# A two-layer graph network on one core: four tiles of h and the s2 row moved ahead of the g and t products

## The chip, the cores and the metric

The kernel runs on one core of one Trainium2 chip. The metric is the device time of one execution in microseconds (us). The core has TensorE (PE, matrix products and transposes), VectorE (DVE), ScalarE (ACT), GpSimd (POOL) and SyncE (SP, which issues all the DMAs here). Each engine runs its own list of instructions strictly in the order in which the kernel writes it, and the lists meet only at semaphores.

## What is computed

There are 16 graphs of 512 nodes with 256 channels. Each goes through two layers, a graph attention layer and a relation layer that share the 512x512 adjacency matrix:

```python
h = relu(layernorm(x))                      # h0 in the kernel
h = h @ W                                   # h
e = leaky_relu(s1[:, None] + s2[None, :])   # s1 = h @ a1, s2 = h @ a2
att = softmax(e * adj, axis=2)
x = x + elu(att @ h + beta * h)
g = relu(layernorm(x))
q, k, v = g @ Wq.T, g @ Wk.T, g @ Wv.T
rel = adj.T * (q @ k.T)
x = x + (rel / norm(rel, axis=2)) @ v
```

All tensors are float32. A product keeps float32 accuracy by splitting each operand into a high part (fp32r) and the rest, and adding hi*hi, hi*lo and lo*hi. So between two products there is always the same pair of operations: ACT copies the high part out of PSUM (`upper_...`, tiles named `_hi`) and DVE subtracts it from the original (`lower_...`, tiles named `_lo`).

## The kernel before, in words

The program is a software pipeline over graphs. `run_steps` calls the `step` function of every engine for i = -1 to 16 with four graphs: `last` = i-1, `cur` = i, `nxt` = i+1 and `later` = i+2 (each `None` outside 0 to 15). In one step a graph in four different stages is worked on: `last` gets its output, `cur` goes through att @ h, the second layer norm and the products t, v and rel, `nxt` gets its h, its scores and its attention, and `later` gets its first layer norm. Steps 1 to 13 have all four graphs.

The order on each engine is written out by hand in its `step`. On PE (L780) a step is: transposes of att (`turn_att`) and of h0 (`turn_h0`), att @ h (`y_tile`, into ps_C), the output product of `last` (`out_product`, into ps_D), `h_tile(0)` and `h_tile(1)` of `nxt` (into ps_A), the transposes of g (`turn_g`, into ps_C), `h_tile(2)` and `h_tile(3)` (into ps_B), `t_product` (into ps_A, so it waits for `h_lo_done[0]`), `turn_s2` (four transposes that lay the row s2 of `nxt` out in ps_B; it waits for both `h_lo_done`), `v_product`, and `rel_product`. The fourth block of `rel_product` goes to the bank ps_D[:, 0], through which the scores z of tiles 1 and 3 also pass, and waits for `e_done[3]` (L774).

On the way from h to the attention, DVE copies the score columns (`copy_s`), ACT makes `h_hi`, DVE makes `h_lo`, PE turns s2, ACT computes z (`scores`, L337), DVE masks it and takes the row maximum (`masked_max`, L478), ACT takes the exponent (`exponent`, L343), DVE inverts the row sum and POOL scales (`scale_and_add_beta`, L246). ACT also writes h0 of the graph `later` (`normalise0`, L308, four activations, once POOL has its `bias0`), which PE needs at `turn_h0` of the following step; SP loads the next x only after it.

DVE writes the output of `last` (`output`, L543) when POOL has computed `inv_norm` (`inverse_norm`, L270, a power of -0.5), and only behind it come `copy_s(0)` and `lower_h(0)` of `nxt`.

PSUM is full: ps_A to ps_D are two banks each, and `attT_ps`, `h_ps`, `s2_ps`, `z_ps`, `rel_ps` and `norm_ps` (L121 to L126) are views of them.

Of the kernel before, what the change touches and what calls it, by code (L numbers as in the profile page):

```python
# [38 lines left out]
def build(nc, x, adj, W, a, beta, Wq, Wk, Wv, out):  # L39
# [4 lines left out]
    with ExitStack() as ctx:  # L44
# [168 lines left out]
        @block.gpsimd  # L213
        def _(pool):
            pool.memset(ident[:], 0.0).then_inc(zeroed, 1)
            pool.memset(ones[:], 1.0).then_inc(consts_made, 1)
            pool.memset(minus_half[:], -0.5).then_inc(consts_made, 1)
            pool.wait_ge(zeroed, 1)
            pool.affine_select(out=ident[:], in_=ident[:], compare_op=ALU.not_equal, fill=1.0, base=0,
                               pattern=[[-1, P]], channel_multiplier=1).then_inc(consts_made, 1)  # L220
            pool.wait_ge(consts_made, 3)

            def moments(mom, small, rstd, bias, tiles, mom_done, var_done, rstd_done, bias_done, normal_done, b):

                wait(pool, normal_done, b.before)
                pool.wait_ge(mom_done, b.now)
                pool.tensor_scalar(small[:, 0, tiles], mom[:, tiles, 1], 1.0, EPS, ALU.mult, ALU.add)
                pool.tensor_scalar(small[:, 1, tiles], mom[:, tiles, 0], -1.0, 0.0, ALU.mult,
                                   ALU.add).then_inc(var_done, 1)
                pool.wait_ge(var_done, b.now)  # L230
                pool.tensor_tensor(rstd[:, tiles], small[:, 0, tiles], minus_half[:, tiles],  # L231
                                   ALU.pow).then_inc(rstd_done, 1)
                pool.wait_ge(rstd_done, b.now)
                pool.tensor_tensor(bias[:, tiles], small[:, 1, tiles], rstd[:, tiles], ALU.mult).then_inc(bias_done, 1)  # L234

            def moments0(b):
                moments(mom0, small0, rstd0, bias0, slice(0, NT), mom0_done, var0_done, rstd0_done, bias0_done,
                        h0_done, b)

            def moments1(half, b):  # L240
                moments(mom1, small1, rstd1, bias1, two(half), mom1_done[half], var1_done[half],
                        rstd1_done[half], bias1_done[half], g_done[half], b)

            def scale_and_add_beta(t, b):
                pool.wait_ge(inv_done[t], b.now)
                pool.tensor_scalar(att[:, t, :], att[:, t, :], row_inv[:, t:t + 1], 1.0, ALU.mult,  # L246
                                   ALU.mult).then_inc(scaled[t], 1)
                pool.wait_ge(scaled[t], b.now)
                d = att[:, t, cols(t)]
                pool.tensor_tensor(d, d, beta_ident[:], ALU.add).then_inc(att_done[t], 1)  # L250

            def rel_low(t, b):
                pool.wait_ge(rel_hi_done[t], b.now)
                pool.tensor_tensor(rel_lo[:, t, :], rel[:, t, :], rel_hi[:, t, :].bitcast(F32),  # L254
                                   ALU.subtract).then_inc(rel_lo_done[t], 1)

            def sum_squares(b):
                wait(pool, norm_mm_done, b.before)
                for t in range(1, NT):
                    pool.wait_ge(squared[t], b.now)  # L260
                    if t > 1:
                        pool.wait_ge(sum_sq_done[t - 2], b.now)
                    else:
                        pool.wait_ge(squared[0], b.now)
                    pool.tensor_tensor(sum_sq[:], squares[:, 0, :] if t == 1 else sum_sq[:], squares[:, t, :],  # L265
                                       ALU.add).then_inc(sum_sq_done[t - 1], 1)

            def inverse_norm(b):
                pool.wait_ge(norm_copied, b.now)
                pool.tensor_tensor(inv_norm[:], norm_sq[:], minus_half[:], ALU.pow).then_inc(inv_norm_done, 1)  # L270

            def residual(b):
                wait(pool, out_added[1], b.before)
                pool.wait_ge(x1p_done[1], b.now)
                pool.tensor_scalar(x1[:], x1p[:], 1.0, -1.0, ALU.mult, ALU.add).then_inc(x1_done, 1)

            def step(last, cur, nxt, later):
                if last:
                    rel_low(2, last)
                    rel_low(3, last)  # L280
                    sum_squares(last)
                if cur:
                    moments1(0, cur)
                    moments1(1, cur)
                if later:
                    moments0(later)
                if last:
                    inverse_norm(last)
                if cur:
                    residual(cur)  # L290
                if nxt:
                    if nxt.index == 0:
                        pool.wait_ge(setup_done, 1)
                    for t in range(NT):
                        scale_and_add_beta(t, nxt)
                if cur:
                    rel_low(0, cur)
                    rel_low(1, cur)

            moments0(Graph(0))  # L300
            run_steps(B, step)

        @block.scalar
        def _(act):
# [72 lines left out]
            def step(last, cur, nxt, later):  # L377
# [24 lines left out]
                    normalise1(1, cur)  # L402
                if nxt:
                    upper_h(0, nxt)
                if cur:
                    upper_gT(0, cur)
                    upper_gT(1, cur)
                if nxt:
                    upper_h(1, nxt)
                if later:  # L410
                    normalise0(later)
                if cur:
                    upper_tT(0, cur)
                    upper_tT(1, cur)
                if nxt:
                    scores(0, nxt)
                    scores(1, nxt)
                if cur:
                    upper_v(0, cur)
                if nxt:  # L420
                    exponent(0, nxt)
                    scores(2, nxt)
                if cur:
                    upper_v(1, cur)
                if nxt:
                    exponent(1, nxt)
                    scores(3, nxt)
                    exponent(2, nxt)
                    exponent(3, nxt)
                if cur:  # L430
                    upper_rel(0, cur)
                    upper_rel(1, cur)
# [5 lines left out]
        def _(dve):  # L438
# [109 lines left out]
            def step(last, cur, nxt, later):  # L548
# [21 lines left out]
                if nxt:  # L570
                    copy_s(0, nxt)
                    lower_h(0, nxt)
                if cur:
                    lower_gT(0, cur)
                    lower_gT(1, cur)
                if nxt:
                    copy_s(1, nxt)
                    lower_h(1, nxt)
                if cur:
                    lower_tT(0, cur)  # L580
                    lower_tT(1, cur)
                if nxt:
                    if nxt.index == 0:
                        dve.wait_ge(adj_in, DMA)
# [1 line left out]
                    masked_max(1, nxt)  # L586
                    invert_sum(0, nxt)
                if cur:
                    lower_v(0, cur)
                if nxt:  # L590
                    masked_max(2, nxt)
                    invert_sum(1, nxt)
                if cur:
                    lower_v(1, cur)
                    rel_mask(0, cur)
                if nxt:
                    masked_max(3, nxt)
                    invert_sum(2, nxt)
                if cur:
                    rel_mask(1, cur)  # L600
                if nxt:
                    invert_sum(3, nxt)
                if cur:
                    rel_mask(2, cur)

            statistics0(Graph(0))
# [24 lines left out]
        def _(pe):  # L631
# [148 lines left out]
            def step(last, cur, nxt, later):  # L780
                if cur:
                    turn_att(0, cur)
                    turn_att(1, cur)
                if nxt:
                    turn_h0(nxt)
                if cur:
                    y_tile(0, cur)
                    turn_att(2, cur)
                    y_tile(1, cur)
                    turn_att(3, cur)  # L790
                    y_tile(2, cur)
                    y_tile(3, cur)
                if last:
                    out_product((0, 1), last)
                    norms(last, cur)
                    out_product((2, 3), last)
                if nxt:
                    if nxt.index == 0:
                        pe.wait_ge(setup_done, 1)
                    h_tile(0, nxt)  # L800
                    h_tile(1, nxt)
                if cur:
                    turn_g(cur)
                if nxt:
                    h_tile(2, nxt)
                    h_tile(3, nxt)
                if cur:
                    t_product(cur, nxt)
                if nxt:
                    turn_s2(nxt)  # L810
                if cur:
                    v_product(cur)
                    rel_product(cur, nxt)

# [22 lines left out]
```

## Time and profile before

| what | value |
|---|---|
| median of 3 runs | 570.38 us (569.13 to 574.38) |
| the profiled execution | 571.9 us, of which its span is 570.0 us |
| PE busy | 513.8 us (90%) |
| PEld (weight loads) | 473.4 us (83%) |
| DVE busy | 379.0 us (66%) |
| ACT busy | 354.5 us (62%) |
| POOL busy | 315.2 us (55%) |
| DMA | 49 GB/s mean |
| TensorE clock granted, mean | 0.981 of full |

The span is the time from the first to the last instruction of the profiled execution. The busy share of an engine is an average over the whole span; PE's matmuls are pipelined, each row's duration reaches some 0.1 to 0.2 us into the next, so where PE runs without a wait the distance between the starts of rows is the measure.

### The profile page before, as it was taken

The numbers are of one execution on the slowest core, as the hardware profiler recorded it, in microseconds if no ns is written. First come the engines' busy times: TensorE is split into PE (matmuls) and PEld (weight loads), VectorE is DVE, ScalarE is ACT, GpSimd is POOL, SyncE is SP. The second block draws the span as 40 slices with busy tenths as digits, with TensorE's granted clock in tenths as the row PEclk, the third lists the DMA queues.
The fourth block names the chain that finished last, engine by engine and source line by source line (L and its number), as shares of the span: only waits on it lengthen the run. The fifth ranks groups of instructions, "written<-read, shape, count | busy, mean of one in ns | idle before, by whom it ended". The sixth has DMA issues, their size and how long they took to land.

```text
span 570.0 us, 10393 instructions
## 1 busy us (share of the span) xinstructions
PE 513.8 (90%) x3610; PEld 473.4 (83%) x3610; DVE 379.0 (66%) x987; ACT 354.5 (62%) x705; POOL 315.2 (55%) x472
## 2 busy tenths in 40 slices
PE   3667999999899999989999999999989999999985
PEld 2566998979888797988889798888979888898975
DVE  2566767677586766758676775867677586767551
ACT  2265838576583857658385765839576583957541
POOL 1133763828376382837648283764828375473834
PEclk9778999999999999999999999999999999999998
DMA  7011121120202112020211202021120202011011
GB/s 248 9 39 41 34 70 42 39 74 6 80 29 74 39 38 75 4 77 32 73 40 40 74 5 88 21 74 39 38 75 22 85 7 75 2 38 37 2 39 37
DMA packets 27541, 27.92 MB, mean 49 GB/s; under 512 B 1378, under 2 KB 26978, under 8 KB 27490
## 3 DMA queue, kind: packets, MB, share of 16 engines
q1 hardware_dynamic: 27490, 27.27, 14.6%
q8 instruction: 29, 0.48, 0.3%
q14 instruction: 22, 0.18, 0.1%
HBM read 18.88 MB, written 8.39 MB: 48 GB/s over the span
## 4 chain that ended last, share of the span: by engine, by line
PE 32%; DVE 26%; ACT 14%; issue 7%; POOL 6%; DVEq 1%; ACTq 0%; POOLq 0%
PE ps_C L658 6%; PE ps_C L654 5%; PE ps_C L659 5%; ACT h L308 4%; DVE bn L441 4%; PE ps_A L672 4%; DVE y_out L543 4%; DVE e L478 3%; PE ps_D L654 3%; ACT h_hi L326 3%; DVE gT_lo L512 3%; ACT att L343 2%; PE ps_D L659 2%; PE ps_D L658 2%; POOL rstd L231 2%
## 5 line engine op out<-in xcount | busy, mean ns | idle before, releaser
L246 POOL TENSOR_SCALAR att<-att,row_inv 128x512 f32<-128x512 f32 x64 | 44.7, 698 | 148.0 <-DVE row_inv L487 147.9
L254 POOL TENSOR_TENSOR rel_lo<-rel,rel_hi 128x512 fp32r<-128x512 f32 x64 | 80.7, 1293 | 7.7 <-ACT rel_hi L371 7.5
L315 ACT ACTIVATE g<-x1p,bias,rstd 128x256 f32<-128x256 f32 x64 | 35.0, 593 | 54.3 <-POOL bias L234 54.3
L658 PE MATMUL ps_C<-h_lo,attT_hi 128*128 128x256 f32 x256 | 66.6, 293 | 0.0
L659 PE MATMUL ps_D<-v_hi,rel_lo 128*128 128x256 f32 x256 | 65.0, 286 | 0.0
L658 PE MATMUL ps_D<-v_lo,rel_hi 128*128 128x256 f32 x256 | 65.0, 286 | 0.0
L659 PE MATMUL ps_C<-h_hi,attT_lo 128*128 128x256 f32 x256 | 63.8, 281 | 0.0
L543 DVE SCALAR_TENSOR_TENSOR y_out<-ps_D,inv_norm,x 128x256 f32<-128x256 f32 x64 | 26.6, 477 | 47.3 <-POOL inv_norm L270 43.7
L343 ACT ACTIVATE att<-e,minus_max 128x512 f32<-128x512 f32 x64 | 46.2, 722 | 18.1 <-DVE minus_max L481 17.0
L491 DVE TENSOR_TENSOR attT_lo<-ps_A,attT_hi 128x512 fp32r<-128x512 f32 x64 | 42.6, 686 | 16.1 <-ACT attT_hi L348 16.1
L658 PEld LDWEIGHTS ps_C<-h_lo,attT_hi 128*128 128x128 f32 x256 | 48.1, 188 | 2.2
L659 PEld LDWEIGHTS ps_D<-v_hi,rel_lo 128*128 128x128 f32 x256 | 49.8, 195 | 0.0
L658 PEld LDWEIGHTS ps_D<-v_lo,rel_hi 128*128 128x128 f32 x256 | 49.7, 194 | 0.0
L659 PEld LDWEIGHTS ps_C<-h_hi,attT_lo 128*128 128x128 f32 x256 | 48.3, 189 | 0.0
L326 ACT ACTIVATE h_hi<-ps_A 128x512 fp32r<-128x512 f32 x16 | 9.5, 596 | 58.4 <-DVE s_sb L468 58.4
L654 PE MATMUL ps_C<-h_hi,attT_hi 128*128 128x256 f32 x256 | 44.8, 297 | 0.7 <-ACT attT_hi L348 0.7
L654 PE MATMUL ps_D<-v_hi,rel_hi 128*128 128x256 f32 x256 | 42.7, 289 | 3.0 <-POOL rel_lo L254 3.0
L265 POOL TENSOR_TENSOR sum_sq<-sum_sq,squares 128x512 f32<-128x512 f32 x32 | 41.4, 1292 | 4.6
L672 PE MATMUL ps_A<-ident,att 128*128 128x128 f32 x256 | 36.9, 277 | 4.7 <-POOL att L250 4.7
L743 PE MATMUL ps_A<-gT_hi,G_hi 128*128 128x512 f32 x64 | 27.0, 422 | 15.6 <-DVE h_lo L472 15.0
L231 POOL TENSOR_TENSOR rstd<-small,minus_half 128x2 f32<-128x2 f32 (+1 forms) x48 | 38.7, 807 | 4.0
L371 ACT ACTIVATE rel_hi<-rel 128x512 fp32r<-128x512 f32 x64 | 37.2, 624 | 3.7 <-DVE rel L529 3.7
(114 smaller groups left out, 1558.6 us busy)
## 6 DMA issues: line engine op xcount, KB each, us to landing
x_sb<-in_x SPq DMA_DIRECT2D x16, 512.0 KB, 3.5
x_res<-in_x SPq DMA_DIRECT2D x16, 512.0 KB, 3.4
out<-y_out SPq DMA_DIRECT2D x16, 512.0 KB, 3.0
adj_sb<-in_adj SPq DMA_DIRECT2D x1, 1024.0 KB, 7.4
w_stage<-in_L_gnn_W SPq DMA_DIRECT2D x1, 256.0 KB
w_stage<-in_L_gnn_Wq SPq DMA_DIRECT2D x1, 256.0 KB
w_stage<-in_L_gnn_Wk SPq DMA_DIRECT2D x1, 256.0 KB
w_stage<-in_L_gnn_Wv SPq DMA_DIRECT2D x1, 256.0 KB
```

Of the source, the lines that this page charges most:

```text
L231: pool.tensor_tensor(rstd[:, tiles], small[:, 0, tiles], minus_half[:, tiles], ALU.pow).then_inc(rstd_done, 1)
L246: pool.tensor_scalar(att[:, t, :], att[:, t, :], row_inv[:, t:t + 1], 1.0, ALU.mult, ALU.mult).then_inc(scaled[t], 1)
L254: pool.tensor_tensor(rel_lo[:, t, :], rel[:, t, :], rel_hi[:, t, :].bitcast(F32), ALU.subtract).then_inc(rel_lo_done[t], 1)
L265: pool.tensor_tensor(sum_sq[:], squares[:, 0, :] if t == 1 else sum_sq[:], squares[:, t, :], ALU.add).then_inc(sum_sq_done[t - 1], 1)
L343: act.activation(att[:, t, :], e[:, t, :], ACT.Exp, bias=minus_max[:, t:t + 1], accum_out=row_sum[:, t:t + 1]).then_inc(exp_done[t], 1)
L371: act.activation(rel_hi[:, t, :], rel[:, t, :], ACT.Copy).then_inc(rel_hi_done[t], 1)
L491: dve.tensor_tensor(attT_lo[:, :, cols(t)], attT_ps[t].rearrange("p (j n) -> p j n", j=NT), attT_hi[:, :, cols(t)].bitcast(F32), ALU.subtr ...
L543: ins = dve.scalar_tensor_tensor(out=y_out[:, t, :], in0=rows(ps_D, t), scalar=inv_norm[:, t:t + 1], in1=x1[:, t, :], op0=ALU.mult, op1=AL ...
L654: pe.matmul(dst, lhs[k][0], rhs[k][0], start=k == 0, stop=False)
L658: pe.matmul(dst, lhs[k][0], rhs[k][1], start=False, stop=False)
L659: mm = pe.matmul(dst, lhs[k][1], rhs[k][0], start=False, stop=k == n - 1)
L672: tr = pe.transpose(attT_ps[t][:, cols(j)], att[:, t, cols(j)], ident[:])
```

## The change

Nothing is added or removed; instructions change places on PE, DVE, ACT and POOL. No wait is edited, but each instruction takes its waits with it.

```diff
@@ PE, step @@
-                    h_tile(0, nxt)
-                    h_tile(1, nxt)
+                    for t in range(NT):
+                        h_tile(t, nxt)
                 if cur:
                     turn_g(cur)
                 if nxt:
-                    h_tile(2, nxt)
-                    h_tile(3, nxt)
+                    turn_s2(nxt)
                 if cur:
                     t_product(cur, nxt)
-                if nxt:
-                    turn_s2(nxt)
-                if cur:
                     v_product(cur)
@@ POOL, step @@
+                if last:
+                    inverse_norm(last)
                 if later:
                     moments0(later)
-                if last:
-                    inverse_norm(last)
@@ ACT, step @@
                     upper_h(0, nxt)
+                    upper_h(1, nxt)
                 if cur:
                     upper_gT(0, cur)
                     upper_gT(1, cur)
                 if nxt:
-                    upper_h(1, nxt)
+                    scores(0, nxt)
+                    scores(1, nxt)
+                    exponent(0, nxt)
+                if cur:
+                    upper_tT(0, cur)
+                    upper_tT(1, cur)
+                if nxt:
+                    scores(2, nxt)
+                    exponent(1, nxt)
+                    scores(3, nxt)
+                if cur:
+                    upper_v(0, cur)
+                if nxt:
+                    exponent(2, nxt)
+                if cur:
+                    upper_v(1, cur)
+                if nxt:
+                    exponent(3, nxt)
                 if later:
                     normalise0(later)
-                if cur:
-                    upper_tT(0, cur)
-                    upper_tT(1, cur)
-                if nxt:
-                    scores(0, nxt)
-                    scores(1, nxt)
...
@@ DVE, step @@
                     copy_s(0, nxt)
                     lower_h(0, nxt)
+                    copy_s(1, nxt)
+                    lower_h(1, nxt)
                 if cur:
                     lower_gT(0, cur)
                     lower_gT(1, cur)
-                if nxt:
-                    copy_s(1, nxt)
-                    lower_h(1, nxt)
-                if cur:
-                    lower_tT(0, cur)
-                    lower_tT(1, cur)
...
                     masked_max(1, nxt)
                     invert_sum(0, nxt)
                 if cur:
-                    lower_v(0, cur)
+                    lower_tT(0, cur)
+                    lower_tT(1, cur)
                 if nxt:
                     masked_max(2, nxt)
                     invert_sum(1, nxt)
                 if cur:
+                    lower_v(0, cur)
+                if nxt:
+                    masked_max(3, nxt)
+                    invert_sum(2, nxt)
+                if cur:
                     lower_v(1, cur)
                     rel_mask(0, cur)
                 if nxt:
-                    masked_max(3, nxt)
-                    invert_sum(2, nxt)
+                    invert_sum(3, nxt)
                 if cur:
                     rel_mask(1, cur)
```

PE, before, from the middle of a step: the end of `h_tile(1)` (ps_A), the transposes of g, and the begin of `h_tile(2)` (ps_B); then, further on, the end of `t_product`, the transposes of s2 (from s_sb) and the begin of `v_product`.

```order
L658 MATMUL ps_A<-W_ext_lo,h0T_hi 128x258
L659 MATMUL ps_A<-W_ext_hi,h0T_lo 128x258
L733 MATMUL ps_C<-ident,g 128x128 x8
L654 MATMUL ps_B<-W_ext_hi,h0T_hi 128x258 x2
L658 MATMUL ps_B<-W_ext_lo,h0T_hi 128x258
```

```order
L743 MATMUL ps_A<-gT_hi,G_hi 128x512
L744 MATMUL ps_A<-gT_hi,G_lo 128x512
L749 MATMUL ps_A<-gT_lo,G_hi 128x512 x4
L756 MATMUL ps_B<-ident,s_sb 128x128 x4
L654 MATMUL ps_C<-WvT_hi,gT_hi 128x256 x2
```

PE, of the change, the same part of a step: the end of `h_tile(3)`, the transposes of g and of s2, and the begin of `t_product` (line numbers are those of the changed kernel).

```order
L656 MATMUL ps_B<-W_ext_lo,h0T_hi 128x258
L657 MATMUL ps_B<-W_ext_hi,h0T_lo 128x258
L731 MATMUL ps_C<-ident,g 128x128 x8
L754 MATMUL ps_B<-ident,s_sb 128x128 x4
L741 MATMUL ps_A<-gT_hi,G_hi 128x512
L742 MATMUL ps_A<-gT_hi,G_lo 128x512
```

What moved: two tiles of h (12 matmuls) stand ahead of the transposes of g instead of behind them, and the four transposes of s2, with their wait for both `h_lo`, stand ahead of the twelve matmuls of `t_product`.

ACT, before, the second half of a step, from `upper_gT` to the last exponents (h0 is L308, z is L337, the exponent L343):

```order
L358 ACTIVATE gT_hi<-ps_C 128x512 x2
L326 ACTIVATE h_hi<-ps_B 128x512
L308 ACTIVATE h0<-x_sb,bias0,rstd0 128x256 x4
L362 ACTIVATE tT_hi<-ps_A 128x512 x2
L337 ACTIVATE ps_B<-ps_B,s_sb 128x512
L337 ACTIVATE ps_D<-ps_B,s_sb 128x512
L367 ACTIVATE v_hi<-ps_C 128x512
L343 ACTIVATE att,row_sum<-e,minus_max 128x512
```

ACT, of the change, from `upper_gT` to h0:

```order
L358 ACTIVATE gT_hi<-ps_C 128x512 x2
L337 ACTIVATE ps_B<-ps_B,s_sb 128x512
L337 ACTIVATE ps_D<-ps_B,s_sb 128x512
L343 ACTIVATE att,row_sum<-e,minus_max 128x512
L362 ACTIVATE tT_hi<-ps_A 128x512 x2
L337 ACTIVATE ps_B<-ps_B,s_sb 128x512
L343 ACTIVATE att,row_sum<-e,minus_max 128x512
L337 ACTIVATE ps_D<-ps_B,s_sb 128x512
L367 ACTIVATE v_hi<-ps_C 128x512
L343 ACTIVATE att,row_sum<-e,minus_max 128x512
L367 ACTIVATE v_hi<-ps_C 128x512
L343 ACTIVATE att,row_sum<-e,minus_max 128x512
```

What moved: the four activations of h0 went from ahead of `tT_hi` to behind the last exponent, and the first scores and the first exponent stand ahead of `tT_hi`.

POOL, before, where it makes the statistics of the graph `later` (small0 to bias0) and the inverse norms of `last`:

```order
L227 TENSOR_SCALAR small0<-mom0 128x4
L228 TENSOR_SCALAR small0<-mom0 128x4
L231 TENSOR_TENSOR rstd0<-small0,minus_half 128x4
L234 TENSOR_TENSOR bias0<-small0,rstd0 128x4
L270 TENSOR_TENSOR inv_norm<-norm_sq,minus_half 128x4
L275 TENSOR_SCALAR x1<-x1p 128x1024
```

POOL, of the change, at the same place:

```order
L270 TENSOR_TENSOR inv_norm<-norm_sq,minus_half 128x4
L227 TENSOR_SCALAR small0<-mom0 128x4
L228 TENSOR_SCALAR small0<-mom0 128x4
L231 TENSOR_TENSOR rstd0<-small0,minus_half 128x4
L234 TENSOR_TENSOR bias0<-small0,rstd0 128x4
L275 TENSOR_SCALAR x1<-x1p 128x1024
```

What moved: `inv_norm` stands ahead of the four instructions of `moments0`.

## Rows read from the trace of the kernel before

**Rows 1.** Waits of PE: engine, line waited for: us in total, times, longest

```profile
PE ps_A L743 <- DVE h_lo L472: 15.0, 13, 1.4
PE ps_D L654 <- DVE row_max L478: 9.9, 13, 1.1
```

**Rows 2.** One step: us, busy (instructions) of PE, PEld, DVE, ACT, POOL, clock, DMA, GB/s

```profile
279.07:312.14 33.07, 31.23 (x227) 28.81 (x226) 23.28 (x61) 21.96 (x44) 19.57 (x30) 1.00 0.15 49
```

**Rows 3.** Timeline of PE in that step: start, us, engine, line, operation [idle before <-releaser]

```profile
280.50 1.03 PE L733 MATMUL ps_C<-ident,g 128*128 128x128 f32 x8
...
282.71 0.28 PE L659 MATMUL ps_B<-W_ext_hi,h0T_lo 128*128 128x258 f32 x1
284.09 0.49 PE L743 MATMUL ps_A<-gT_hi,G_hi 128*128 128x512 f32 x1 [1.10 <-DVE h_lo L472]
...
286.99 0.60 PE L756 MATMUL ps_B<-ident,s_sb 128*128 128x128 f32 x4
287.35 0.48 PE L654 MATMUL ps_C<-WvT_hi,gT_hi 128*128 128x256 f32 x2
...
294.15 0.39 PE L659 MATMUL ps_D<-tT_hi,gT_lo 128*128 128x512 f32 x1
295.28 0.73 PE L654 MATMUL ps_D<-tT_hi,gT_hi 128*128 128x512 f32 x2 [0.74 <-DVE row_max L478]
...
296.77 1.03 PE L672 MATMUL ps_A<-ident,att 128*128 128x128 f32 x8
...
298.54 0.71 PE L654 MATMUL ps_C<-h_hi,attT_hi 128*128 128x256 f32 x4
299.17 0.38 PE L658 MATMUL ps_C<-h_lo,attT_hi 128*128 128x256 f32 x1
```

**Rows 4.** Timeline of DVE in that step

```profile
277.72 0.13 DVE L534 COPY norm_sq<-ps_C 128x4 f32<-128x4 f32 x1
280.96 1.66 DVE L543 SCALAR_TENSOR_TENSOR y_out<-ps_D,inv_norm,x 128x256 f32<-128x256 f32 x4 [3.11 <-POOL inv_norm L270]
282.53 0.15 DVE L468 COPY s_sb<-ps_A 128x4 f32<-128x4 f32 x1
283.35 0.69 DVE L472 TENSOR_TENSOR h_lo<-ps_A,h_hi 128x512 fp32r<-128x512 f32 x1 [0.67 <-ACT h_hi L326]
283.96 1.28 DVE L512 TENSOR_TENSOR gT_lo<-ps_C,gT_hi 128x512 fp32r<-128x512 f32 x2
...
294.54 0.68 DVE L478 CUSTOM_DVE_ANT_0 e<-ps_D,adj_sb 128x512 f32<-128x512 f32 x1
```

**Rows 5.** Timeline of POOL in that step

```profile
277.96 0.19 POOL L227 TENSOR_SCALAR small<-mom 128x4 f32<-128x4 f32 x1 [0.26 <-DVE mom L446]
...
279.74 1.01 POOL L270 TENSOR_TENSOR inv_norm<-norm_sq,minus_half 128x4 f32<-128x4 f32 x1
```

**Rows 6.** Timeline of ACT in that step

```profile
282.72 0.60 ACT L326 ACTIVATE h_hi<-ps_A 128x512 fp32r<-128x512 f32 x1 [3.89 <-DVE s_sb L468]
...
285.83 2.06 ACT L308 ACTIVATE h<-x_sb,bias,rstd 128x256 f32<-128x256 f32 x4
...
288.75 0.65 ACT L337 ACTIVATE ps_B<-ps_B,s_sb 128x512 f32<-128x512 f32 x1
...
290.59 0.72 ACT L343 ACTIVATE att<-e,minus_max 128x512 f32<-128x512 f32 x1
```

**Rows 7.** Timeline of ACT, exponent of tile 3 in step -1

```profile
34.14 0.73 ACT L343 ACTIVATE att<-e,minus_max 128x512 f32<-128x512 f32 x1 [0.23 <-DVE minus_max L481]
```

**Rows 8.** Timeline of PE, turn_h0 in step 0 and t_product in step 14

```profile
35.20 1.61 PE L681 MATMUL ps_B<-ident,h 128*128 128x128 f32 x8
...
514.43 0.40 PE L743 MATMUL ps_A<-gT_hi,G_hi 128*128 128x512 f32 x1
```

**Rows 9.** Two stretches of step 0, columns as in rows 2

```profile
44.00:50.00 6.00, 2.31 (x17) 1.71 (x16) 4.15 (x16) 2.80 (x6) 3.71 (x11) 1.00 0.27 87
50.00:53.40 3.40, 3.40 (x17) 3.21 (x16) 2.10 (x4) 1.52 (x3) 1.41 (x3) 0.50 0.00 0
```

More of the change, by code:

```diff
@@ L408, in step @@
                 if nxt:
-                    upper_h(1, nxt)
-                if later:
-                    normalise0(later)
+                    scores(0, nxt)
+                    scores(1, nxt)
+                    exponent(0, nxt)
                 if cur:
@@ L420, in step @@
                 if nxt:
-                    exponent(0, nxt)
-                    scores(2, nxt)
+                    exponent(2, nxt)
                 if cur:
@@ L425, in step @@
                 if nxt:
-                    exponent(1, nxt)
-                    scores(3, nxt)
-                    exponent(2, nxt)
                     exponent(3, nxt)
+                if later:
+                    normalise0(later)
                 if cur:
@@ L593, in step @@
                 if cur:
-                    lower_v(1, cur)
-                    rel_mask(0, cur)
+                    lower_v(0, cur)
                 if nxt:
@@ L599, in step @@
                 if cur:
-                    rel_mask(1, cur)
+                    lower_v(1, cur)
+                    rel_mask(0, cur)
                 if nxt:
@@ L603, in step @@
                 if cur:
+                    rel_mask(1, cur)
                     rel_mask(2, cur)
```

## The prediction

> **What bounds the kernel now.** I read the busy shares first: PE is busy 90% of the span, no other engine over 66%. The waits of PE come next [rows 1]: in the 13 steps that hold four graphs it waits twice, for h_lo ahead of t_product and for row_max ahead of the last block of rel_product. Then one such step in the table of windows [rows 2]: 33.07 us, PE busy 31.23 of them at a granted clock of 1.00. So PE's own work sets the pace, the clock is full, and only the two waits can be won. The timeline of PE [rows 3] gives their true size, since a row's modelled end lies behind the point where the next could have been issued. The last matmul of h_tile(3) starts at 282.71 and such matmuls follow each other by 0.12, so PE was free at 282.83 and started t_product at 284.09: 1.26 us. The third block of rel_product is issued up to 294.15 + 0.23 = 294.38 and the fourth starts at 295.28: 0.90 us. The first instruction after a pause takes about 0.1 longer each time (0.49 against 0.40 for a 512-column matmul [rows 3, 8]), so the two waits cost about 2.36 us of 33.07. A third, small one hides in y_tile(0): four matmuls from 298.54, then L658 at 299.17, 0.63 later where four times 0.12 is 0.48; it waits some 0.15 for attT_lo(0).
>
> **Why these waits are there.** The first: h_lo(0) is late because DVE writes y_out first, and y_out waits for inv_norm. norm_sq is in SBUF at 277.72 + 0.13 = 277.85 [rows 4], POOL takes up moments0 at 277.96 and comes to inv_norm at 279.74 [rows 5], and y_out starts at 280.96. The second: e of tile 3 is written at 294.54 [rows 4], since the scores start only at 288.75, behind h0, which holds ACT for 2.06 us from 285.83 [rows 6].
>
> **The change, first wait.** All in the clock of this step, in which h_tile(0) starts at 279.07, the begin of the window [rows 2].
> - POOL: inv_norm can start 0.15 after norm_sq, at 278.00. From its start to that of y_out it is 280.96 - 279.74 = 1.22, so y_out starts at 279.22 instead of 280.96. moments0 then ends about where inv_norm ended, and its only reader, h0, is now later too: that costs nothing.
> - PE: h_tile(0) and (1) take 280.50 - 279.07 = 1.43, so all four are through at 281.93; with turn_g PE is at 282.83 as before, the same work in another order.
> - DVE: y_out to copy_s(0) is 282.53 - 280.96 = 1.57, so copy_s(0) is at 280.79 (h_tile(1) is finished by then, 280.50 and a drain of 0.16). copy_s to h_lo is 283.35 - 282.53 = 0.82, h_lo to the next on DVE 0.61. So h_lo(0) is at 281.61, copy_s(1) at 282.22 (h_tile(3) drained at 282.09), h_lo(1) at 283.04, finished 0.69 later at 283.73, and 0.05 later, as in the row before, PE starts turn_s2: 283.78.
> - PE then waits from 282.83 to 283.78, which is 0.95 instead of 1.26. The four s2 transposes take 287.35 - 286.99 = 0.36 plus 0.1 after a pause: t_product at 284.24, v_product 284.24 + (286.99 - 284.09) - 0.1 = 287.04 instead of 287.35. **Gain 0.3 us**, not 1.26: the stall on h_lo(0) becomes one on h_lo(1), with turn_s2 as the waiting instruction and t_product queued behind it. gT_hi, which now stands behind h_hi(1) on ACT, is ready by about 283.6 and covered.
>
> **Second wait.** z can be computed from 284.5, 4.2 us sooner than 288.75. By durations [rows 6], ACT reaches the end of v_hi(0) after four scores of 0.65, two exponents of 0.72, two tT_hi and a v_hi of 0.60: 5.8 us, at 290.3. DVE still needs v_lo(0), 0.69, and e(3), 0.68 and 0.08 for the accumulator: e_done[3] at 291.8. PE wants it at 294.38 - 0.31 = 294.07, so 2.2 us are in hand. **Gain 0.90 + 0.1 = 1.0 us.** lower_tT moves behind two masked_max on DVE, but tT_hi no longer waits for h0: tT_lo(1) ends at about 288.8, and rel_product wants it at 289.9.
>
> **What is late next: h0 and attT.** From 284.5 the exponents end after 2.6 + 2.9 + 2.4 = 7.9 us, with hand-overs at 292.6. h0 follows until 292.6 + 2.06 = 294.7. PE now reaches turn_att at 296.77 - 1.3 = 295.5 and turn_h0 0.87 later at 296.3: 1.6 us in hand, so h0 costs nothing there. But rel_hi(0) to (2) stand between h0 and attT_hi(0): 294.7 + three times 0.55 is 296.3, attT_hi(0) to 296.9, attT_lo(0) to 297.6, and y_tile(0) wants it at 298.54 - 1.3 + 0.48 = 297.7. That just fits, with 0.1 in hand. If it fits the old 0.15 wait goes too; I count 0.1. A step gains **0.3 + 1.0 + 0.1 = 1.4 us**, thirteen steps 18.2 us. POOL's rel_lo no longer waits behind late att tiles, so nothing gets later there. SP issues the next load of x only behind h0, so that moves back with it; its reader, statistics0, stands behind all of att @ h in the following step.
>
> **The ends.** In step -1 no products cover h0. The last exponent ends at 34.14 + 0.73 + 0.1 [rows 7], h0 follows until about 36.7 to 37.0, and turn_h0 of step 0, which ran at 35.20 [rows 8], waits for it: a loss of **1.5 us**. Step 0: before, PE waited for g and then ran 3.4 us at half clock, 1.2 GHz, after being busy only 2.31 of 6.00 us [rows 9]; now h_tile(2) and (3) fill a wait, but the h_lo(1) chain follows. Between a gain of 1.5 (no half clock) and a loss of 1.3 (half clock longer), I take a gain of 0.4. Step 14 has no `later`: no moments0 delayed y_out, and t_product started at 514.43 [rows 8] without a wait. There the new wait is a pure loss, (284.24 - 282.83) - 0.37 = 1.0, half of it given back since h0 no longer keeps anything and attT_hi(0) of step 15 comes sooner: **0.5 us** lost. Ends together: a loss of 1.6.
>
> **Sum.** -18.2 + 1.6 = -16.6 us. The profiled execution took 571.9 us (span 570.0), 1.5 above the median of 570.38; off its own time 555.3, off the median 553.8 us.
>
> **The rivals.**
> - *h0 as cork.* All hangs on ACT's queue: exponents, h0, rel_hi, attT_hi in one line. If the exponents end 1.2 us later than walked (DVE is late with e behind v_lo), attT_lo(0) is 1.1 late for y_tile(0), a step gains 0.3, and the time is 570.38 - 3.9 + 1.6 = 568.1. For it: only 0.1 us in hand. Against: durations in the walk overlap by up to 0.1 each in the rows, and the hand-overs were counted.
> - *Only the first part works*, since rel_product meets another wait in place of e_done[3] (out_added or tT_lo): 13 x 0.3 - 1.6 = 2.3 gained, 568.1. Against: y_out is earlier and tT_lo has 1.1 us in hand.
> - *Slower.* turn_s2 ahead of t_product puts y_out, two copies and two h_lo in one chain before PE's big product. If y_out isn't earlier (norm_sq reaching POOL only once it has taken up moments0, by the table a matter of 0.1 us), the chain ends at 283.78 + 1.74 = 285.52, PE waits 2.7 us, and the step is longer by 1.74 - 1.4 = 0.34: 13 x 0.34 + 1.6 = 6.0, so 576.4 us. It turns to a loss once h_lo(1) is over 1.4 us later than walked. Against: on POOL inv_norm no longer has anything of this kind in front.
> - *The clock.* From 281.93 to 284.24 PE would do nothing but transposes and wait, longer than at any place before in such a step. A fall of the clock as in step 0 doubles 3.4 us of work there to cost 1.7 a step [rows 9]: 13 x (1.7 - 1.4) + 1.6 = 5.5, so 575.9 us. Against: the step before held a wait of 1.26 at 1.00 throughout [rows 2]. Beside it stands the Trainium skill, TensorE: Matmul & The Clock Gate, Part 4: PE-mode transpose, which says that the full clock does not engage for work in transpose mode. By that rule this rival would be likely; no row here isolates a stretch of transposes of that length, and the 16 transposes in a row from 296.77 lie inside the stretch that was granted 1.00.
>
> **How the numbers follow.** A change of under 1% is about what a measurement of this kernel can't tell from none; the bounds are 564.7 and 576.1 us. The forecast has 0.80. Its bounds: a step gains between 1.1 (no front gain, attT just late) and 1.7 (a chain of hand-overs shorter by 0.3), the ends lose between 1.0 and 3.4 (half clock longer): from -21.1 to -10.9, that is 549.3 to 559.5. The cork has 0.07, only the first part 0.05, the slower chain 0.04 and the clock 0.04. The range of 549 to 560 leaves these four out. Faster by over 1%: 0.80 and part of the cork, 0.82; slower by over 1%: half of the last two, 0.04; within 1% the rest, 0.14.
>
> **What the profile would show.** PE's wait for row_max gone; its wait at L743 replaced by one at turn_s2 for h_lo, of about 0.9 us, in 14 steps; y_out starting 0.2 us after h_tile(0), with DVE's wait for inv_norm down from 3.1 to about 1.4; h0 on ACT behind the exponents, ending ahead of turn_h0; no wait of y_tile(0) for attT; a step of 31.7 us at a clock of 1.00; one wait of about 1.5 us for h0 in step 0. A wait at turn_s2 of over 2 us, a wait of y_tile(0) over 0.3 us in each step or a clock under 1.00 there would prove me wrong.

## The result, and the profile after

The changed kernel takes 555.17 us (median of 4 runs, 553.54 to 556.15), the kernel before 572.01 us in the same job (569.13 to 574.38): a ratio of 0.970, 95% interval 0.965 to 0.976. The forecast was 553.8 us, range 549 to 560.

| what | before | after |
|---|---|---|
| profiled execution | 571.9 us | 554.7 us |
| its span | 570.0 us | 552.8 us |
| PE busy | 513.8 us (90%) | 508.5 us (92%) |
| DVE, ACT, POOL busy | 66%, 62%, 55% | 69%, 65%, 57% |
| TensorE clock granted, mean | 0.981 | 0.975 |

The waits of PE between 66 and 490 us of the changed kernel (line waited for: us in total, times, longest) are a single group, where before there were two [rows 1]:

```profile
PE ps_B L754 <- DVE h_lo L472: 11.5, 13, 1.2
```

The wait for the last row maximum is gone, the one for h_lo(0) has become one for h_lo(1) at turn_s2. The same stretch of PE's timeline as in [rows 3], changed kernel:

```profile
272.35 0.40 PE L652 MATMUL ps_A<-W_ext_hi,h0T_hi 128*128 128x258 f32 x2
...
275.24 1.04 PE L731 MATMUL ps_C<-ident,g 128*128 128x128 f32 x8
277.10 0.62 PE L754 MATMUL ps_B<-ident,s_sb 128*128 128x128 f32 x4 [0.83 <-DVE h_lo L472]
277.48 0.48 PE L741 MATMUL ps_A<-gT_hi,G_hi 128*128 128x512 f32 x1
...
280.36 0.40 PE L652 MATMUL ps_C<-WvT_hi,gT_hi 128*128 128x256 f32 x2
...
287.31 0.61 PE L652 MATMUL ps_D<-tT_hi,gT_hi 128*128 128x512 f32 x2
288.67 1.03 PE L670 MATMUL ps_A<-ident,att 128*128 128x128 f32 x8
...
290.33 0.73 PE L652 MATMUL ps_C<-h_hi,attT_hi 128*128 128x256 f32 x4
...
291.97 0.60 PE L670 MATMUL ps_A<-ident,att 128*128 128x128 f32 x4
```

Read from h_tile(0) at 272.35, as the forecast was read from 279.07: turn_s2 comes 4.75 us later (forecast 4.71), v_product 8.01 (7.97), turn_att 16.32 (16.4; before 17.70), and the fourth block of rel_product has no wait. The chain ahead of turn_s2 on the other engines, the answer to [rows 4] and [rows 5]:

```profile
271.00 0.13 DVE L534 COPY norm_sq<-ps_C 128x4 f32<-128x4 f32 x1
272.44 1.66 DVE L543 SCALAR_TENSOR_TENSOR y_out<-ps_D,inv_norm,x 128x256 f32<-128x256 f32 x4 [1.30 <-POOL inv_norm L270]
274.01 0.15 DVE L468 COPY s_sb<-ps_A 128x4 f32<-128x4 f32 x1
274.83 0.69 DVE L472 TENSOR_TENSOR h_lo<-ps_A,h_hi 128x512 fp32r<-128x512 f32 x1 [0.67 <-ACT h_hi L326]
275.44 0.16 DVE L468 COPY s_sb<-ps_B 128x4 f32<-128x4 f32 x1
276.26 0.69 DVE L472 TENSOR_TENSOR h_lo<-ps_B,h_hi 128x512 fp32r<-128x512 f32 x1 [0.66 <-ACT h_hi L326]
```

```profile
271.21 1.01 POOL L270 TENSOR_TENSOR inv_norm<-norm_sq,minus_half 128x4 f32<-128x4 f32 x1 [0.23 <-DVE norm_sq L534]
272.31 0.20 POOL L227 TENSOR_SCALAR small<-mom 128x4 f32<-128x4 f32 x1
```

y_out now starts 0.09 us after h_tile(0), where it was 1.89 before. And ACT, the answer to [rows 6]: the scores start as soon as s2 is turned, h0 runs behind the last exponent, and attT_hi follows the three rel_hi at once.

```profile
277.76 0.66 ACT L337 ACTIVATE ps_B<-ps_B,s_sb 128x512 f32<-128x512 f32 x1 [0.47 <-PE ps_B L754]
...
285.29 0.73 ACT L343 ACTIVATE att<-e,minus_max 128x512 f32<-128x512 f32 x1 [0.42 <-DVE minus_max L481]
...
286.01 2.07 ACT L308 ACTIVATE h<-x_sb,bias,rstd 128x256 f32<-128x256 f32 x4
287.99 1.66 ACT L371 ACTIVATE rel_hi<-rel 128x512 fp32r<-128x512 f32 x3
289.55 1.06 ACT L348 ACTIVATE attT_hi<-ps_A 128x512 fp32r<-128x512 f32 x2
```

**Where the 17.2 us of span went**, by the starts of instructions on PE in the two profiled executions (turn_s2 of step -1, then turn_att of a step):

| stretch | before | after | difference | forecast |
|---|---|---|---|---|
| start to turn_s2 of step -1 | 27.84 | 26.54 | -1.3 | 0 |
| to turn_att of step 1 | 36.66 | 40.78 | +4.1 | +1.1 |
| thirteen intervals, to turn_att of step 14 | 430.81 | 410.46 | -20.35 | -18.2 |
| rest | 74.69 | 75.02 | +0.3 | +0.5 |

The first row is the start-up, in which all the kernels here run the same instructions on PE; it took between 24.49 and 28.24 us in their profiles. The third is 1.57 us a step.

The second is the loss at the start. turn_s2 to turn_h0 of step 0 is 1.56 longer (forecast 1.5), turn_h0 to h_tile(0) 0.80 longer (8.89 for 8.09), and h_tile(0) to the next turn_att 1.76 longer (22.97 for 21.21). PE in step 0 of the changed kernel:

```profile
35.46 1.94 PE L679 MATMUL ps_B<-ident,h 128*128 128x128 f32 x8 [1.66 <-ACT h L308]
37.05 1.20 PE L652 MATMUL ps_C<-h_hi,attT_hi 128*128 128x256 f32 x4
...
50.55 0.66 PE L731 MATMUL ps_C<-ident,g 128*128 128x128 f32 x4 [1.64 <-ACT g L315]
53.28 1.09 PE L754 MATMUL ps_B<-ident,s_sb 128*128 128x128 f32 x4 [2.07 <-DVE h_lo L472]
```

and the windows there (us, busy and instructions of PE, PEld, DVE, ACT, POOL, then granted clock, DMA share, GB/s):

```profile
33.00:37.00 4.00, 2.34 (x12) 1.97 (x11) 1.33 (x3) 3.70 (x9) 1.94 (x4) 0.50 0.09 28
...
50.00:53.00 3.00, 0.66 (x4) 0.42 (x4) 1.32 (x3) 2.17 (x6) 2.39 (x4) 0.82 0.00 0
53.00:55.00 2.00, 1.72 (x6) 1.58 (x7) 1.33 (x3) 0.98 (x3) 0.00 (x0) 0.50 0.00 0
...
57.00:59.00 2.00, 2.00 (x6) 1.55 (x6) 0.16 (x1) 0.33 (x2) 1.15 (x2) 0.56 0.00 0
```

y_tile(0) at 37.05 starts at a granted clock of 0.50, which is 1.2 GHz, and the clock is at this level once more from about 52 to almost 59 us, behind a stretch in which PE waited 1.64 us for g and then 2.07 us for h_lo with four transposes between. Before, this second stretch was 3.4 us long [rows 9]. Whether the change made it longer is taken up below, with the kernel that has inverse_norm alone moved.

### The profile page after: what moved, and what is told of

It reads as the page before. It is cut to its first block, busy times and chain, and to the rows that moved or that the text cites. A ratio compares the mean times of both kernels' runs of the same rounds, so it can differ in the third digit from the quotient of the medians.

```text
span 552.8 us, 10393 instructions
## 1 busy us (share of the span) xinstructions
PE 508.5 (92%) x3610; PEld 475.0 (86%) x3610; DVE 380.7 (69%) x987; ACT 357.1 (65%) x705; POOL 317.5 (57%) x472
## 4 chain that ended last, share of the span: by engine, by line
PE 66%; DVE 16%; ACT 7%; POOL 6%; issue 4%; DMA 1%; SPq 1%; DVEq 0%; POOLq 0%; ACTq 0%
PE ps_C L656 9%; PE ps_C L652 8%; PE ps_C L657 8%; PE ps_A L670 5%; DVE y_out L543 4%; DVE h_lo L472 4%; PE ps_D L652 4%; PE ps_D L657 4%; PE ps_D L656 4%; ACT h_hi L326 3%; PE ps_A L652 3%; PE ps_A L741 3%; PE ps_A L656 3%; PE ps_A L657 3%; PE ps_A L742 3%
## 5 line engine op out<-in xcount | busy, mean ns | idle before, releaser
L343 ACT ACTIVATE att<-e,minus_max 128x512 f32<-128x512 f32 x64 | 46.7, 730 | 15.5 <-DVE minus_max L481 15.5
L652 PEld LDWEIGHTS ps_D<-v_hi,rel_hi 128*128 128x128 f32 x256 | 35.6, 195 | 3.4 <-issue 3.4
L375 ACT ACTIVATE squares<-rel 128x512 f32<-128x512 f32 x64 | 38.3, 629 | 0.0
```

The costliest lines, as they stand in the source:

```text
L343: act.activation(att[:, t, :], e[:, t, :], ACT.Exp, bias=minus_max[:, t:t + 1], accum_out=row_sum[:, t:t + 1]).then_inc(exp_done[t], 1)
L375: act.activation(squares[:, t, :], rel[:, t, :], ACT.Square).then_inc(squared[t], 1)
L652: pe.matmul(dst, lhs[k][0], rhs[k][0], start=k == 0, stop=False)
```

## Experiments: each part alone, and taken back

The forecast rests on four claims: the earlier y_out is worth only 0.3 us and the scores 1.0; turn_s2 has to stand ahead of t_product; ACT's line from the exponents over h0 to attT has no slack; the loss at the start comes from h0. Four kernels of one job, with the kernel before at 572.1 us (9 runs).

**inverse_norm moved back in the changed kernel.**

```diff
-                if last:
-                    inverse_norm(last)
                 if later:
                     moments0(later)
+                if last:
+                    inverse_norm(last)
```

> The changed kernel with one thing undone: on GpSimd inverse_norm stands behind moments0 again. Theory A (the chain y_out, copy_s, h_hi, h_lo of both halves ends the one wait that TensorE has left, at turn_s2): y_out starts some 1.75 us later in each of 13 steps, the wait at turn_s2 grows from 0.83 to about 2.6 us, a step goes from 31.5 to about 33.2 us, and the time is 555 + 13 x 1.75 = 578 us, slower than the kernel before. Rival B (the gain comes from the earlier scores alone, and y_out is covered by the four h tiles): the same time as the changed kernel, 555 us.

Measured: 588.21 us, ratio to before 1.029 (1.024 to 1.033). Rival B falls: without this move the rest of the change makes the kernel slower. But theory A's 578 is 10 us short. The profile has steps of two lengths, from turn_att to turn_att (columns as above):

```profile
275.39:308.59 33.20, 30.59 (x225) 28.80 (x224) 23.37 (x61) 21.91 (x45) 19.56 (x30) 1.00 0.16 48
308.59:343.54 34.95, 32.24 (x226) 30.13 (x225) 23.37 (x61) 22.29 (x45) 19.86 (x30) 0.95 0.14 46
```

The first is the 33.2 us expected. Eight of the thirteen are of the second kind, with a mean clock of 0.95. Where it falls can be seen around turn_s2 of such a step:

```profile
258.35 1.04 PE L731 MATMUL ps_C<-ident,g 128*128 128x128 f32 x8
262.35 1.08 PE L754 MATMUL ps_B<-ident,s_sb 128*128 128x128 f32 x4 [2.96 <-DVE h_lo L472]
263.08 0.77 PE L741 MATMUL ps_A<-gT_hi,G_hi 128*128 128x512 f32 x1
```

The first matmul of t_product takes 0.77 instead of 0.48, and the following ones 0.63 instead of 0.40: the lower level of the clock, behind a pause of 2.96 us. Eight such steps at some 1.6 us are 13 us, which with the 578 expected makes the 590.8 us of the profiled execution. But the length of the pause alone does not decide. The same pause of 2.96 us stands in another step, and there the clock stayed at 1.00:

```profile
160.76 0.62 PE L754 MATMUL ps_B<-ident,s_sb 128*128 128x128 f32 x4 [2.96 <-DVE h_lo L472]
161.14 0.48 PE L741 MATMUL ps_A<-gT_hi,G_hi 128*128 128x512 f32 x1
```

The eight steps in which the clock fell had pauses of 2.50 to 2.96 us, the five others of 2.60 to 2.96. So the delay of y_out counts in full, and in some of the steps the clock adds to it; what picks these steps the profile doesn't show.

**inverse_norm alone, in the kernel before.** The same two blocks in the other order; nothing else moves.

> The kernel before with one part of the change alone: on GpSimd inverse_norm ahead of moments0; nothing else moves. Theory A: y_out, h_lo(0) and all behind it on VectorE and ScalarE come 1.75 us sooner, the wait of t_product for h_lo (1.26 us with what it costs behind it) is gone, and the wait of the fourth block of rel_product for the last row maximum shrinks from 0.9 to about 0.5 us. A step is 31.3 us, the ends stay as before: 571 - 13 x 1.75 = 548 us, less than the changed kernel. Rival B (the earlier scores carry the gain, the order of inv_norm little): 568 us or more. Rival C (h0 waits for its bias, which is now 1.1 us later, and takes the gain back from the scores): 31.7 us a step, 553 us.

Measured: 548.65 us, ratio 0.958 (0.953 to 0.963): theory A. A single move of one GpSimd instruction gives more than the whole change. What is left of PE's waits in it, and the step:

```profile
PE ps_D L654 <- DVE row_max L478: 4.7, 13, 0.6
```

```profile
285.01:316.27 31.26, 30.97 (x226) 28.75 (x224) 23.30 (x62) 22.04 (x46) 19.62 (x30) 1.00 0.17 52
```

t_product no longer waits, and since VectorE and ScalarE are ahead by 1.75 us while PE is ahead by 1.3 only, the second wait has shrunk from 0.74 to 0.27 [rows 3]:

```profile
283.52 0.73 PE L654 MATMUL ps_D<-tT_hi,gT_hi 128*128 128x512 f32 x2 [0.27 <-DVE row_max L478]
```

The move of inverse_norm and all the other moves of the change make a table (us) in which the parts don't add:

| | other moves not made | other moves made |
|---|---|---|
| inverse_norm behind moments0 | 572 | 588 |
| inverse_norm ahead | 549 | 555 |

This run also shows how far step 0 moves by itself. In steps -1 and 0 there is no `last`, so up to step 1 PE and all the other engines run just what they run in the kernel before. Yet turn_s2 of step -1 to turn_att of step 1 took 39.15 us instead of 36.66: y_tile(0) started at the lower clock without any wait for h0 (the same row takes 0.71 us in the kernel before):

```profile
35.11 1.20 PE L654 MATMUL ps_C<-h_hi,attT_hi 128*128 128x256 f32 x4
```

And in the middle of step 0 the clock was low from about 48 to 55, for almost 7 us instead of 3.4; one window of it:

```profile
52.00:54.00 2.00, 2.00 (x8) 1.77 (x8) 0.46 (x3) 0.79 (x2) 0.00 (x0) 0.50 0.00 0
```

**h0 ahead of the scores in step -1 only**, in the changed kernel (`if later and not cur` ahead of scores, `if later and cur` behind the exponents):

> The changed kernel, but in step -1 alone (where no products of a current graph run) h0 of the later graph is written ahead of the scores, as in the kernel before. Theory A (the two ends give back 4 us of the gain, 1.8 of them by turn_h0 of step 0 waiting for h0, and 0.6 by a half clock after that wait): turn_h0 of step 0 no longer waits, 2.4 us less, 553 us. Rival B (the loss at the start has its cause in step 0, in the h_lo chain and the half clock there): 555 us.

Measured: 550.33 us, ratio 0.961 (0.957 to 0.965). turn_h0 of step 0 has no wait and comes 7.34 us behind turn_s2 instead of 8.92: this is the 1.6 us of the wait. From turn_s2 of step -1 to turn_att of step 1 it is now 24.49 to 62.97, 38.48 us, instead of 40.78. These 2.3 us look like the 2.4 of theory A, but that is luck: the other part of the 2.4, the half clock behind the wait for h0, did not go away. y_tile(0) starts at the lower clock with no wait in front of it:

```profile
33.40 1.20 PE L654 MATMUL ps_C<-h_hi,attT_hi 128*128 128x256 f32 x4
```

turn_h0 to h_tile(0) is even longer than in the changed kernel, 9.37 for 8.89. What made up for it is a shorter stretch of half clock in the middle of step 0 (0.52 from 50 to 53, 1.00 behind it), with h_tile(0) to turn_att at 21.77 for 22.97, though the order there is that of the changed kernel. So the wait for h0 costs its own 1.6 us, and the half clock of step 0 is not its doing. The median is below both the 553 and the 555 expected, 4.8 us under that of the changed kernel. Of the profiles, this one is 3.2 us the shorter: 2.3 as said, 2.05 in the start-up (turn_s2 at 24.49 against 26.54) and 0.1 in the thirteen steps, less 1.25 behind them. What makes up the rest of the 4.8 is not shown.

**turn_s2 behind t_product again**, in the changed kernel:

> The changed kernel with turn_s2 behind t_product again on TensorE; all other orders as changed. Theory A (the scores' line on ScalarE, with h0 and rel_hi behind it, has next to no slack, so s2 has to come before t): t_product starts 0.6 us sooner, but z comes 2.6 us later; tT_hi stands behind the first exponent, so rel_product waits about 1.5 us for tT_lo, and y_tile(0) about 1 us for attT; a step is about 34 us and the time about 587 us. Rival B (the wait at turn_s2 is simply the price of its place and the scores have room): a step is 31.2 us, the time 552 us.

Measured: 595.20 us, ratio 1.038 (1.034 to 1.043), a step of 34.18. Its waits of PE:

```profile
PE ps_A L652 <- DVE tT_lo L517: 26.5, 15, 1.8
PE ps_A L741 <- ACT gT_hi L358: 12.3, 16, 1.8
PE ps_C L652 <- ACT attT_hi L348: 7.2, 14, 0.8
```

Theory A with its two places: rel_product waits 1.8 for tT_lo, which stands behind the first exponent, and y_tile(0) 0.5 for attT. A third wait in the list was not named: t_product waits 0.7 for gT_hi, which stands behind h_hi(1), and so starts 0.54 us sooner behind turn_g than in the changed kernel. The time is 8 us above the 587 expected: in the profile some 2 us ahead of the thirteen steps, 3 in them (34.3 us on average) and 3 behind them. PE's order fits those of ACT and DVE: this one move taken back costs 40 us.

In one of its thirteen steps the clock fell, to a mean of 0.95 and with a step of 35.78 us, behind the pause ahead of rel_product:

```profile
405.34 0.80 PE L652 MATMUL ps_A<-tT_hi,gT_hi 128*128 128x512 f32 x2 [1.77 <-DVE tT_lo L517]
```

The last transposes lie some 5 us ahead of it, with v_product between. So the clock can fall behind a pause that has no transposes beside it; in the other twelve steps the same pause, 1.74 to 1.77 us, left it at 1.00.

## Experiments: slack, dose, and a better order

Three kernels of a second job, with the kernel before at 570.59 us (15 runs).

**A longer h0.** One activation more ahead of the four of h0 in the changed kernel, into a tile of its own:

```diff
+                act.activation(spare[:], x_sb[:, 0, :], ACT.Relu, bias=bias0[:, 0:1], scale=rstd0[:, 0:1])
                 for t in range(NT):
```

> The changed kernel with h0 made longer: one more activation of 128x256 (0.49 us, into a tile that nobody reads) ahead of the four of h0. Theory A (exponents, h0, rel_hi and attT_hi are one line on ScalarE with no slack against y_tile(0)): y_tile(0) waits for attT by 0.45 us in each of 13 steps, plus 0.5 at turn_h0 of step 0, 561.5 us. Rival B (there is room behind h0): at most the 0.5 us of step 0, 555.7 us.

Measured: 561.16 us, ratio 0.983 (0.981 to 0.985), and a step of 31.98 instead of 31.50, all of the added 0.49 us. PE's new wait is the one named:

```profile
PE ps_C L654 <- ACT attT_hi L350: 2.5, 14, 0.3
```

The waits that the trace shows are only a part; turn_att to turn_att(2), the stretch with y_tile(0) in it, went from 3.27 to 3.75 us in most steps, which is all of the 0.48. So there is no slack on ACT from h0 to attT: 22 us of work in a step of 31.5, and yet an instruction more here costs its length.

**A longer inverse_norm.** One power more ahead of the real one on GpSimd in the changed kernel, into a tile of its own (1.01 us):

```diff
                 pool.wait_ge(norm_copied, b.now)
+                pool.tensor_tensor(spare[:], norm_sq[:], minus_half[:], ALU.pow)
                 pool.tensor_tensor(inv_norm[:], norm_sq[:], minus_half[:], ALU.pow).then_inc(inv_norm_done, 1)
```

> The changed kernel with inverse_norm made longer: one more power of 1.01 us on GpSimd ahead of it, into a tile that nobody reads. With inverse_norm moved back the same chain was 1.75 us later and TensorE's pause at turn_s2 2.6 to 3.0 us; half the granted clock behind that pause in more than half of the steps made it dearer than its length. Theory A (the pause grows by just the delay, and at 1.85 us the clock stays at full): a step of 32.5 us, 555.2 + 13 x 1.0 = 568 us. Rival B (the clock falls behind a pause of 1.85 us too): 568 + 8 x 1.65 = 581 us. Rival C (y_out is covered up to some point): 560 us.

Measured: 570.47 us, ratio 1.000 (0.998 to 1.002). Two neighbouring steps of it:

```profile
199.43:231.89 32.46, 30.68 (x225) 28.86 (x224) 23.38 (x61) 22.05 (x45) 20.71 (x30) 1.00 0.16 50
231.89:266.25 34.36, 32.23 (x225) 30.00 (x224) 23.37 (x61) 22.31 (x45) 20.86 (x31) 0.95 0.15 47
```

Eleven steps are like the first, 0.95 longer than before the addition, and two like the second. The pause at turn_s2 was 1.68 to 1.84 us in the eleven, and 2.12 and 2.13 in the two; here is one of either kind:

```profile
220.32 0.62 PE L756 MATMUL ps_B<-ident,s_sb 128*128 128x128 f32 x4 [1.78 <-DVE h_lo L474]
...
253.13 0.62 PE L756 MATMUL ps_B<-ident,s_sb 128*128 128x128 f32 x4 [2.13 <-DVE h_lo L474]
```

The same two steps have a longer pause in the changed kernel as well (1.16 for 0.83), so 0.33 of their length is not the clock's. Theory A for the chain, and B in part for the clock: 13 x 0.95 + 2 x 1.6 = 15.6 us, on the 555.2 of the changed kernel 571. The pauses at turn_s2 in order: of 0.83 to 1.16 us, no step with a lowered clock; of 1.68 to 1.84, none of eleven; of 2.12 and 2.13, both; of 2.50 to 2.96, eight of thirteen. Longer pauses go with more falls, but there is no length here that divides the steps.

**Two moves only, in the kernel before**: inverse_norm ahead of moments0, and on VectorE the last masked_max ahead of the first rel_mask.

```diff
                 if cur:
                     lower_v(1, cur)
-                    rel_mask(0, cur)
                 if nxt:
                     masked_max(3, nxt)
                     invert_sum(2, nxt)
                 if cur:
+                    rel_mask(0, cur)
                     rel_mask(1, cur)
```

> The kernel before with two moves: inverse_norm ahead of moments0 (the run of that alone took 548.65 us, a step 31.25), and on VectorE masked_max(3) and invert_sum(2) of the next graph ahead of rel_mask(0) of the current one. Theory A (the only wait left in a step is that of the fourth block of rel_product for the last row maximum, 0.27 us and some 0.2 around it, and this is 0.6 us sooner when one 0.6 us instruction stands behind it): no wait of TensorE in a full step, a step of 30.8 us, 542 to 543 us. Rival B (rel_mask(0) is what ScalarE needs for rel_hi and attT, so the 0.6 us come back at y_tile(0)): a step of 31.1 us, 547 us.

Measured: 541.43 us (539.48 to 543.19), ratio 0.949 (0.946 to 0.951). It beats both kernels: 29 us under the one before in the same job, 14 under the 555.17 of the changed one. A full step:

```profile
310.33:341.21 30.88, 30.85 (x225) 28.75 (x224) 23.19 (x63) 22.14 (x45) 19.69 (x30) 1.00 0.16 52
```

PE is busy 30.85 of 30.88 us, and none of the waits that the trace names lies in a full step. A small one is hidden all the same, as in the kernel before, since a row's modelled end covers it. turn_att to turn_att(2) takes 3.63 us here:

```profile
310.33 1.03 PE L672 MATMUL ps_A<-ident,att 128*128 128x128 f32 x8
...
313.96 0.60 PE L672 MATMUL ps_A<-ident,att 128*128 128x128 f32 x4
```

It was 3.46 in the kernel before and 3.30 in the changed one. So rival B holds in small: about 0.17 us of the gain came back at y_tile(0), and some 0.3 us a step could still be won there.

## Why the forecast held, point by point

- *What bounds the kernel.* Right: two waits of about 2.36 us with what lies around them, in 33.07. The kernel with two moves, which removes both but adds 0.17 to the small one at y_tile(0), has a step of 30.88, 2.19 less, and 2.36 - 0.17 is just this.
- *First wait.* The chain was right link by link (turn_s2 at 4.75 against 4.71 us, a wait of 0.83 us behind the last row's modelled end, about 1.0 when counted from 276.1, where PE could have gone on, as the forecast's 0.95 was), and so was its nature: h_lo(1) in place of h_lo(0). But "gain 0.3" is the value of the whole front part, and it hides that inverse_norm alone is worth 1.8 us a step in the kernel before and 1.7 in the changed one. With it in place the other moves lengthen a step, from 31.26 to 31.50, since they ask for h_lo(1) ahead of t_product.
- *Second wait.* Right: gone. The measured step gain of 1.57 is 0.17 over the 1.4 of the sum. turn_att to turn_att(2) shrank from 3.46 to 3.30, so the wait of y_tile(0) went with its full 0.15.
- *h0 and attT.* "That just fits, with 0.1 in hand" was the closest call and it was right; the longer h0, whose 0.49 us came out as 0.48 a step, shows that it was no more than that. The rival of h0 as cork did not happen by this margin alone.
- *The ends: here a term was wrong.* For step 0 "I take a gain of 0.4" out of bounds of -1.5 to +1.3; in this pair of profiles it lost 2.56 (0.80 and 1.76), outside the bound. Both pieces are half clock. That y_tile(0) could start at 1.2 GHz was not in the sum at all, and the stretch in the middle of step 0 was almost 7 us long instead of 3.4. But neither is shown to come from the change: with inverse_norm alone moved the same instructions as before met both, and took 2.49 us more over the same stretch. Of the loss at the start only the 1.56 us of the wait for h0 are shown to be the change's. The waits of step -1 and step 14 were sized rightly (1.56 for 1.5, 0.3 for 0.5).
- *The number.* 553.8 against 555.17 is closer than the terms were. The steps gave 2.2 us more than the sum, the ends lost 2.8 more, and the start-up happened to be 1.3 shorter; these nearly cancelled, which is luck.
- *The rival "slower".* Its mechanism is real: put y_out back and the time is 588 us. Its price of 576.4 was short by 12, in the main because it priced the pause without the clock; this rival and the next came together.
- *The rival of the clock.* It did not happen: the stretch of transposes and pause kept the full clock (275.24 to 277.48 in the changed kernel, granted 1.00). By the sentence of the Trainium skill cited ahead (TensorE: Matmul & The Clock Gate, Part 4) the clock should have suffered there; with a pause of 0.83 us this case doesn't bear it out, with pauses of 2.1 to 3.0 us it fell in part of the steps. With turn_s2 behind t_product it fell once behind a pause of 1.77 us without transposes beside it, so they are not needed for a fall; whether they have a share in the others was not tried.

## What to carry to other kernels

When the engine that bounds a kernel waits for a chain, look first for a short instruction early in the chain that stands behind work nobody is waiting for: one power of 1.01 us on the idlest engine, 1.8 us late, was worth 23 us in 16 graphs, and it took one line. Reordering the consumers around a late producer is worth less than the profile seems to promise, because each move asks for something else sooner; try each part alone, since here the whole was slower than one of its parts. An engine at 65% can have no slack in one stretch: add a dummy instruction of known length there, and the time says it.

## What was not expected of the hardware

- A pause of TensorE can have a price beyond its length, and not in each step of one run: with pauses of 2.50 to 2.96 us the clock fell to half in eight of thirteen steps, with 1.68 to 1.84 in none of eleven, and with 2.12 and 2.13 in both. A pause of 2.96 did it in one step and not in another, and at another place in the step one of 1.77 did it once in thirteen. A fall makes its step about 1.6 us longer here.
- The start-up up to the first turn_s2 took from 24.49 to 28.24 us in profiles of kernels whose start-up is the same, and half-clock stretches in step 0 came and went likewise (step 0 is 31.48 us in the kernel before, 33.98 with inverse_norm alone, whose instructions are the same up to there, and 31.49 with the two moves). The single profile moves by some 3 us for that reason, more than most moves of one instruction at the ends are worth.
